# Convolution stage done pair by pair instead of all four samples at once

### What does this kernel compute?

```python
# x (32, 64, 1024); per sample: grouped convolution (9 taps, 4 groups), context, bias
c = conv1d(x, weight, pad=4, groups=4) + (cond @ c_weight.T)[:, :, None] + bias[:, None]
# feed-forward with weights tiled four times along the input, and rank-2 terms
def qlora(v, wq, A, B): return v @ tile(wq, (1, 4)).T + 0.5 * (v @ A.T @ B.T)
x = x + qlora(silu(qlora(c, w1q, a1, b1)) * qlora(c, w3q, a3, b3), w2q, a2, b2)
# attention over 8 kernels from an MLP of cond (2 hidden layers, gelu), a 1x1 convolution by it
att = softmax(gelu(gelu(cond @ W0 + b0) @ W1 + b1) @ W2 + b2)
y = einsum(att @ W_k, x) + att @ bias_k
# router over 64 experts, the 8 largest weights
s = softmax(y @ router_weight.T + router_bias); w8 = s kept where in its top 8
x = x + y * sum(w8) + w8 @ expert_bias
```

### What does the change do?

Fold, turning of x, convolution, turning back and rounding each run once for each pair. x is laid out by pair and comes in four DMAs again, each with two quarters of one pair. The convolution's weights move from a DMA of their own into packB; the MLP's constants leave packA for a new packM, loaded behind packA and the rank-2 weights. Weight 0 comes in one DMA, ahead of ash. On TensorE the MLP's two matmuls and the attention move behind layer (0,3); on ScalarE the rounding of weight 1 moves ahead of the MLP's two Gelu steps. There are 62 warm-up matmuls for 72, then 4 and 8 for 16 and 8.

```diff
 WARM_TAIL = 6
-WARM = 72
-WARM_TURN = (16, 8, 0, 0)
+WARM = 62
+WARM_FOLD, WARM_OUT = 4, 8
...
 
-FA, NA = fields([("W0", HIDC), ("W1", HIDC), ("W2", KEXP), ("b0", 1), ("b1", 1), ("b2", KEXP),
-                 ("zlo", 1), ("blo", 1), ("wtail", 1), ("rem", 1), ("z2lo", 1),
-                 ("cwT", CH), ("cbias", 1), ("conv", STEPS * CH)])
-FB, NB = fields([("condT", NS), ("cwT2", 2 * CH), ("cbias2", 2), ("both", YC), ("ident", P)])
+FA, NA = fields([("zlo", 1), ("blo", 1), ("wtail", 1), ("rem", 1), ("z2lo", 1), ("cwT", CH), ("cbias", 1), ("conv", STEPS * CH)])
+FB, NB = fields([("condT", NS), ("cwT2", 2 * CH), ("cbias2", 2), ("both", YC), ("ident", P), ("pairs", STEPS * CH)])
+FM, NM = fields([("W0", HIDC), ("W1", HIDC), ("W2", KEXP), ("b0", 1), ("b1", 1), ("b2", KEXP)])
...
-            for q in range(FOLD):
-                sp.dma_start(x8[:, q], x8_d[:, q]).then_inc(in_x[q], 16)
-            sp.dma_start(pairs[:], pairs_d).then_inc(in_pairs, 16)
+            for p in range(PAIRS):
+                for h in range(2):
+                    own = slice(2 * h, 2 * h + 2)
+                    sp.dma_start(x8[:, p, own], x8_d[:, p, own]).then_inc(in_x[p][h], 16)
+            load_w(0)
             sp.dma_start(ashT[:], ash_d).then_inc(in_ash, 16)
-            for e in range(2):
-                sp.dma_start(wraw[:, 0, own_w(e)], w_d[0][:, own_w(e)]).then_inc((in_w_half, in_w[0])[e], 16)
+            load_w(1)
             sp.dma_start(pa[:], packA).then_inc(in_a, 16)
-            load_w(1)
             sp.wait_ge(zero_lora, 1)
             for q in range(NQD):
                 sp.dma_start(braw[q * QD:q * QD + TERMS * LR], b_d[q]).then_inc(in_lora, 16)
+            sp.dma_start(pm[:], packM).then_inc(in_m, 16)
...
 
             def hidden_cond(n):
                 act.wait_ge(mlp_ps, n + 1)
-                act.activation((h1T, h2T)[n][:], ps[:, 4, n * NS:(n + 1) * NS], ACT.Gelu, bias=A(("b0", "b1")[n]))\
+                act.activation((h1T, h2T)[n][:], ps[:, 4, n * NS:(n + 1) * NS], ACT.Gelu, bias=M(("b0", "b1")[n]))\
...
             act.dma_start(pb[:], packB).then_inc(in_b, 16)
             act.wait_ge(ones_ok, 1)
             spark_of(0, ACT.Gelu)
-            for q in range(FOLD):
-                keep_xT(q)
-            act.wait_ge(in_w_half, 16)
+            keep_xT(0)
+            conv_out(0)
+            round_xs(0)
+            keep_xT(1)
+            conv_out(1)
+            act.wait_ge(in_w[0], 16)
             act.activation(wH[:, 0, own_w(0)], wraw[:, 0, own_w(0)], ACT.Copy).then_inc(wH_half, 1)
-            conv_out()
-            round_xs()
+            round_xs(1)
+            act.activation(wH[:, 0, own_w(1)], wraw[:, 0, own_w(1)], ACT.Copy).then_inc(wH_ok, 1)
             act.wait_ge(yT_ps, 1)
             act.activation(yst[:], ps[:, 6, 0:TOK], ACT.Copy).then_inc(yst_ok, 1)
-            act.wait_ge(in_w[0], 16)
-            act.activation(wH[:, 0, own_w(1)], wraw[:, 0, own_w(1)], ACT.Copy).then_inc(wH_ok, 1)
+            split_w(1)
+            act.wait_ge(in_m, 16)
             hidden_cond(0)
             hidden_cond(1)
             spark_of(2, ACT.Silu)
-            split_w(1)
...
-            def fold():
-                dve.wait_ge(in_x[0], 16)
-                dve.wait_ge(in_x[1], 16)
-                dve.tensor_tensor(qsum[:, 0], x8[:, 0], x8[:, 1], ALU.add).then_inc(folded, 1)
-                dve.wait_ge(in_x[2], 16)
-                dve.wait_ge(folded, 1)
-                dve.tensor_tensor(qsum[:, 1], qsum[:, 0], x8[:, 2], ALU.add).then_inc(folded, 1)
-                dve.wait_ge(in_x[3], 16)
-                dve.wait_ge(folded, 2)
-                dve.tensor_tensor(xf[:], qsum[:, 1], x8[:, 3], ALU.add).then_inc(folded, 1)
-            def conv_out():
-                dve.wait_ge(conv_ps, 1)
+            def fold(p):
+                for h in range(2):
+                    dve.wait_ge(in_x[p][h], 16)
+                    dve.tensor_tensor(qsum[:, p, h], x8[:, p, 2 * h], x8[:, p, 2 * h + 1], ALU.add).then_inc(folded, 1)
+                dve.wait_ge(folded, 3 * p + 2)
+                dve.tensor_tensor(xf[:, 2 * p:2 * p + 2], qsum[:, p, 0], qsum[:, p, 1], ALU.add).then_inc(folded, 1)
+            def conv_out(p):
+                dve.wait_ge(conv_ps, p + 1)
                 dve.wait_ge(cb_ok, 2)
-                by = cb8[:, 0].rearrange("p (n i) -> p n i", i=1).to_broadcast([P, PAIRS, P])
-                dve.tensor_tensor(cs[:, 0], ps[:, 0, 0:PAIRS * P].rearrange("p (n i) -> p n i", i=P), by, ALU.add).then_inc(cs_dve, 1)
+                dve.tensor_scalar(cs[:, p, 0], ps[:, conv_bank(p, 0), 0:P], cb8[:, 0, p:p + 1], None, ALU.add).then_inc(cs_dve, 1)
 
             def split_w(i):
                 dve.wait_ge(wH_ok, i + 1)
...
             dve.memset(ones[:], 1.0).then_inc(ones_ok, 1)
-            fold()
+            fold(0)
             dve.wait_ge(cb_ps, 1)
             for h in range(2):
-                dve.tensor_scalar(cb8[:, h], ps[:, 2, h * PAIRS:(h + 1) * PAIRS], B("cbias2")[:, h:h + 1], float(FOLD), ALU.add, ALU.mult)\
-                    .then_inc(cb_ok, 1)
+                dve.tensor_scalar(cb8[:, h], ps[:, 3, TOK + h * PAIRS:TOK + (h + 1) * PAIRS], B("cbias2")[:, h:h + 1], float(FOLD), ALU.add,
+                                  ALU.mult).then_inc(cb_ok, 1)
+            conv_out(0)
+            fold(1)
+            low_xs(0)
+            conv_out(1)
+            split_w_half(0, 0)
+            low_xs(1)
+            split_w_half(0, 1)
             dve.wait_ge(in_ash, 16)
             dve.tensor_reduce(partA[:], ashT[:, :, PAD:YC:TAPS].rearrange("p t r -> p r t"), AX.X, ALU.add).then_inc(partA_ok, 1)
-            conv_out()
...
                 else:
                     dve.tensor_copy(y2[0:LOW, a, :, :, 1:TAPS + 1], by).then_inc(y_ok, 1)
+            split_w_half(1, 0)
+            dve.wait_ge(in_a, 16)
             dve.wait_ge(sumA_ps, 1)
             dve.tensor_scalar(cbn[:], ps[:, 5, 40:40 + PAIRS], A("cbias"), None, ALU.add).then_inc(cbn_ok, 1)
...
@@ -641,7 +653,6 @@
                 .then_inc(cbz_step, 1)
             dve.wait_ge(cbz_step, 1)
             dve.tensor_scalar(cbz[:], cbz[:], SCALING, None, ALU.mult).then_inc(cbz_ok, 1)
-            split_w_half(1, 0)
...
-            def turn_x(q):
-                pe.wait_ge(in_x[q], 16)
-                for n in range(NS):
-                    ins = pe.transpose(ps[:, xT_bank(q), n * P:(n + 1) * P], x8[:, q, n, PAD // PHASE:PAD // PHASE + P], B("ident"))
-                ins.then_inc(turned_x, 1)
-            def conv():
-                pe.wait_ge(in_pairs, 16)
-                pe.wait_ge(folded, 3)
+            def turn_x(p):
+                for q in range(FOLD):
+                    if q % 2 == 0:
+                        pe.wait_ge(in_x[p][q // 2], 16)
+                    for n in range(2):
+                        at = (q % 2 * 2 + n) * P
+                        ins = pe.transpose(ps[:, xT_bank(p, q // 2), at:at + P], x8[:, p, q, n, PAD // PHASE:PAD // PHASE + P], B("ident"))
+                    if q % 2:
+                        ins.then_inc(turned_x, 1)
+            def conv(p):
+                pe.wait_ge(folded, 3 * p + 3)
+                if p:
+                    pe.wait_ge(cb_ok, 2)
                 for j in range(STEPS):
-                    for k in range(2):
+                    for n in range(2):
                         for h in range(2):
-                            ins = pe.matmul(ps[halves[k], h, 0:PAIRS * P].rearrange("p (n i) -> p n i", i=P), pairs[halves[h], j, :],
-                                            xf[halves[h], k * PAIRS:(k + 1) * PAIRS, j:j + P], start=(j == 0), stop=(j == STEPS - 1),
-                                            skip_group_check=True)
+                            ins = pe.matmul(ps[halves[n], conv_bank(p, h), 0:P], pair_w[halves[h], j, :], xf[halves[h], 2 * p + n, j:j + P],
+                                            start=(j == 0), stop=(j == STEPS - 1), skip_group_check=True)
...
-            def turn_conv():
-                to = ps[:, 3, :].rearrange("p (t k n h w) -> p h n k t w", t=PHASE, k=2, n=PAIRS, h=2)
+            def turn_conv(p):
+                pe.wait_ge(xT_ok, 2)
+                to = ps[:, turned_bank(p), 0:TOK].rearrange("p (t n h w) -> p h n t w", t=PHASE, n=2, h=2)
                 for h in range(2):
                     if h == 0:
-                        pe.wait_ge(cs_dve, 1)
+                        pe.wait_ge(cs_dve, p + 1)
                     else:
-                        pe.wait_ge(cs_act, PAIRS)
-                    for n in range(PAIRS):
-                        ins = pe.matmul(to[:, h, n], cs[:, h, n, :], B("ident").rearrange("p (k t w) -> p k t w", k=2, t=PHASE),
-                                        start=True, stop=True, is_transpose=True, skip_group_check=True)
+                        pe.wait_ge(cs_act, p + 1)
```

(134 more changed lines are left out.)

### What did one profiled run look like?

The page is one execution under the profiler, slowest core; times in us unless marked ns, Lnnn a source line. Parts: engine busy times, 40 slices in busy tenths (PEclk is TensorE's granted clock), DMA queues, the critical chain, the costliest instruction groups (busy, mean ns, idle before and its releaser), DMA issues.

```text
span 92.6 us, 1871 instructions; the slowest of 8 cores (91.7 to 92.6 us)
## 1 busy us (share of the span) xinstructions
PE 84.7 (91%) x752; PEld 72.7 (78%) x752; DVE 60.2 (65%) x124; ACT 46.7 (50%) x90; POOL 11.9 (13%) x22
## 2 busy tenths in 40 slices
PE   5999999998989999999999999999999999997600
PEld 5999856987879899899998966767577898896400
DVE  0006543639998999999979979793449006775930
ACT  4102755495599977979975579000000564136200
POOL 7200000003000000000000000198880000000000
PEclk9999999999999999999999999999999999999995
DMA  1999999999999999999710000000000000014041
GB/s 15 254 194 257 309 307 260 344 402 381 337 308 342 347 342 317 350 343 329 258 62 0 0 0 0 0 0 7 0 0 0 0 0 0 0 54 173 0 167 66
DMA packets 5440, 15.11 MB, mean 163 GB/s; under 512 B 772, under 2 KB 1288, under 8 KB 5432
## 3 DMA queue, kind: packets, MB, share of 16 engines
q1 hardware_dynamic: 5288, 14.84, 49.8%
q10 hardware_dynamic: 144, 0.15, 0.6%
HBM read 13.94 MB, written 1.05 MB: 162 GB/s over the span
## 4 chain that ended last, share of the span: by engine, by line
issue 40%; PE 16%; DMA 14%; SPq 12%; POOL 9%; DVE 3%; DVEq 1%; ACT 1%; POOLq 0%
DMA pc<-packC 14%; PE ps L914 4%; POOL mixed L338 3%; SPq L279 3%; POOL mixed L340 3%; SPq L294 2%; POOL mixed L342 2%; PE ps L936 2%; SPq L285 2%; PE ps L891 1%; SPq L289 1%; PE ps L967 1%; POOL agg L345 1%; PE ps L893 1%; PE ps L892 1%
## 5 line engine op out<-in xcount | busy, mean ns | idle before, releaser
L838 PE MATMUL ps<-xsH,wL 128*128 128x256 f32 x88 | 23.5, 290 | 0.7 <-DVE wL L523 0.4
L839 PE MATMUL ps<-xsH,wH 128*128 128x256 f32 x88 | 22.4, 278 | 0.0
L838 PEld LDWEIGHTS ps<-xsH,wL 128*128 128x128 f32 x88 | 16.5, 188 | 2.1 <-DVE wL L523 0.6
L844 PE MATMUL ps<-xsL,wH 128*128 128x256 f32 x88 | 17.3, 278 | 0.0
L839 PEld LDWEIGHTS ps<-xsH,wH 128*128 128x128 f32 x88 | 16.5, 188 | 0.0
L844 PEld LDWEIGHTS ps<-xsL,wH 128*128 128x128 f32 x88 | 13.3, 188 | 0.0
L523 DVE TENSOR_TENSOR wL<-wraw,wH 128x1024 fp32r<-128x1024 f32 x9 | 11.0, 1221 | 0.9 <-ACT wH L391 0.9
L404 ACT ACTIVATE hr<-ps 128x256 f32<-128x256 f32 x22 | 8.0, 380 | 5.5 <-PE ps L844 4.7
L429 ACT ACTIVATE flT<-ps 128x512 f32<-128x512 f32 (+1 forms) x5 | 2.5, 509 | 16.1 <-PE ps L914 16.0
L391 ACT ACTIVATE wH<-wraw 128x1024 fp32r<-128x1024 f32 x10 | 10.5, 1052 | 0.0
L738 PE MATMUL ps<-warm 128*128 128x128 bf16 x102 | 8.1, 251 | 1.0 <-POOL warm L322 1.0
(11 more groups left out here) (149 smaller groups left out, 137.0 us busy)
## 6 DMA issues: line engine op xcount, KB each, us to landing
wraw<-w SPq DMA_DIRECT2D x10, 512.0 KB, 12.7
w2raw<-w SPq DMA_DIRECT2D x7, 512.0 KB, 18.3
x<-x SPq DMA_DIRECT2D x4, 264.0 KB, 6.1
xn<-xn SPq DMA_DIRECT2D x2, 512.0 KB, 18.8
out<-fl SPq DMA_DIRECT2D x3, 256.0 KB, 2.3
pc<-packC SPq DMA_DIRECT2D x1, 596.0 KB, 12.9
wraw<-w SPq DMA_DIRECT2D x2, 256.0 KB, 8.6
ebn<-eb SPq DMA_DIRECT2D x1, 512.0 KB, 18.4
```

Of the source, the lines that this page charges most:

```text
L838: pe.matmul(to, lo, xsH[:, f], start=(f == 0 and m == 0 and not last), stop=False, skip_group_check=True)
L839: pe.matmul(to, hi, xsH[:, f], start=False, stop=False, skip_group_check=True)
L844: ins = pe.matmul(to, wH[:, i % WRING, at:at + P], xsL[:, f], start=False, stop=(last and f == FT - 1), skip_group_check=True)
```

### How fast was the old version?

| what | value |
| --- | --- |
| time, median of 2 runs | 94.99 us (94.58 to 95.39) |
| the profiled execution: its own time, its span | 94.39 us, 92.6 us |
| busy share of the span: TensorE, VectorE, ScalarE | 91%, 65%, 50% |
| TensorE warm-up matmuls (line 738), from | 0.99 us |
| first transpose of x, all four: 264 KB each, median issue to landing | 7.21 us, 6.1 us |
| packB (149 KB), pairs (160 KB): issue to landing | 4.3 us, 7.5 us |
| starts of layer (0,0), (0,1), (0,2), (0,3) | 15.40, 16.86, 18.32, 20.14 us |
| starts of layer (1,0), (1,1) | 21.48, 22.18 us |
| mean granted TensorE clock of the cores | 0.983 to 0.996 |

### What happened to the run time?

Slower: a run takes 4.5% more time than it did.

The changed kernel takes 99.52 us (median of 11 runs, 98.95 to 101.2) where the kernel before takes 95.23 us (10 runs, 94.53 to 96.5) beside it: the ratio is 1.0454, with a 95% interval of 1.0407 to 1.05. It is slower by 4.3 us, outside the range of the prediction.

The account below looks back on a forecast made before the run. TensorE was taken as the limit from the first layer, at 15.4 us, until near the end. The kernel before, 94.99 us, plus 1.7 us for layer (2,0) starting later gave 96.7 us, range 95.3 to 98.0.

Parts of the forecast that it names:

- The delay: Before layer (2,0): the MLP's later second hidden step holds up bH, BT and zT; start at 27.8 us, not 26.06 us.
- What the idle time does to the clock: Behind TensorE's wait before layer (2,0): the prediction entered no clock term, only the wait's 1.7 us.
- the wait of 1.7 us: Behind layer (1,3): TensorE waits, layer (2,0) starts late, and nothing later has slack to give the 1.7 us back.
- The gain at the start: Before layer (0,0): pairing the convolution brings its start to 15.1 us, a gain of only 0.3 us.
- the path: Before layer (0,0): behind the last piece of x, some 0.8 us later, only pair 1's convolution stands, about 1.3 us.
- The opposite case: At the start: overlapping pairs start the layers near 13.5 us, the MLP's chain moves up; 94.8 us or a little less.

Follow-up runs that it names:

- the kernel with 0.8 to 0.9 us of idle time: Changed kernel with ScalarE's rounding of the rank-2 weights moved ahead of the MLP's Gelu steps, VectorE's order left as it was: 96.29 us, ratio 1.0126.

### Why the prediction missed

The main cause of the measured slowdown is the MLP's later place in the engines' orders. It costs twice, once in waiting and once in clock. With this reordering alone, put into the kernel before, the time went from 95.02 to 98.85 us. With the rounding of the rank-2 weights and BT taken out from behind the MLP, and the rest of the change left in, it was 94.76 us, where the changed kernel takes 99.52 us.

- **The delay, right.** The prediction said that ScalarE, working in order, would come to the rounding of the rank-2 weights (bH) only behind the MLP's Gelu steps, and that BT, zT and the rest of weight 2 would follow late. The interval between the starts of layers (0,0) and (2,0) was forecast at 12.7 us (27.8 less 15.1) and measured at 12.66 us (before: 10.75 us), with TensorE idle for 2.7 us in front of the rank-2 matmuls. Both parts of the forecast hold on core 0: the second Gelu ended 6.3 us behind layer (0,0), as forecast, and layer (2,0) started 6.44 us behind that, where 6.4 us were forecast. This interval alone is 1.9 us of the slowdown. The Trainium skill ("PSUM — Partial Sum Buffer", section "Engine vs sequencer instructions") calls the queues of ScalarE, VectorE and GpSimd strict FIFO. The trace agrees: ScalarE sat idle for 3.70 us in front of the first Gelu, with bH behind it in its list. bH's data were there in time: moved ahead of the Gelu steps, it ran from 18.95 us on one core, where it had run from 24.09 us.
- **What the idle time does to the clock, missing.** This is the main step that failed. The prediction ended its sum with the wait of 1.7 us and put what follows a wait at nothing, without a reason. In the profiled execution of the changed kernel the granted clock fell to 1.2 GHz on all eight cores, on three while TensorE idled for those 2.7 us and on five in the 1.6 us behind them. It stayed there for 3.4 us on five cores and for 6.8 us on three, although TensorE was busy again. The stretch from layer (2,0) to the last VectorE instruction grew from 63.0 to 65.0 us on the mean of the cores. With part of the idle time filled by warm-up matmuls and the wait left as it was, that stretch was 63.2 us and the time 98.23 us. This is the term whose absence put the time outside the range. The Trainium skill ("TensorE: Matmul & The Clock Gate", section "Terms") puts the penalty of a low clock at its duration times the missing share of the pulses. Here that is half of 3.4 us, an estimate of 1.7 us, and the trace agrees: against the 63.0 us of before the five cores lost 1.4 to 1.8 us. On the other three, 5.2 to 5.5 us of the 6.8 us lie behind the start of layer (2,0); half of that is 2.6 to 2.8 us, and they lost 2.4 to 2.8 us.
- **The gain at the start, wrong.** Layer (0,0) was forecast at 15.1 us, 0.3 us earlier. It came at 16.06 us on the mean of the cores, 0.3 us later (15.75 us before), and spread from 14.7 to 17.2 us where it had spread from 15.4 to 16.2 us. By the traces, pairing did not shorten TensorE's row of work: from the first context matmul to layer (0,0) it takes 8.4 us on the two best cores (mean of all 9.0 us), where it took 8.5 us on four (mean 8.7 us). Two convolutions of 1.32 us replace one of 2.39 us, and pair 1's x is turned behind all of pair 0 (11.76 us on core 0). TensorE waited for pair 0's x on two cores (1.1 and 0.6 us), for ash, now behind weight 0, on three (0.2 to 1.3 us), and for packB, now 309 KB, on four (0.6 to 1.4 us, all ahead of the first context matmul). The waits for x and ash come to 0.5 us on the mean of the cores between the first context matmul and layer (0,0), where waits for loads and for VectorE in that stretch came to 0.1 us before; without them the row takes 8.6 us in both kernels. Which load costs how much was not tried apart. The step that failed is the path: only pair 1's convolution was to stand behind the last piece of x, made 0.8 us later by packB's larger load. TensorE waited for pair 1's x on no core (VectorE did on one, for 0.2 us); when that piece was there, TensorE was still busy with pair 0. The first context matmul, which needs packB, started at 7.0 us on the mean in both kernels.
- **The opposite case, that an earlier first layer would pay for the later MLP, did not occur.** It needed the first layers at 13.5 us, and no core came before 14.7 us.

The sum on the mean of the cores: 0.3 us (start) and 1.9 us (wait) and 2.0 us (clock) make 4.2 us, where 4.3 us were measured.

### What carries over to other kernels?

Before moving a small step to a later place in one engine's list, follow what stands behind it in every list it blocks. Here two Gelu steps of 0.26 us and a copy of 0.15 us held up the preparation of the main loop. When a forecast contains idle time on TensorE in mid-kernel, enter what the clock does afterwards as a second term: here a gap of 2.7 us cost 1.9 us in waiting and 2.0 us more in clock. Where a wait cannot be removed, matmuls that do nothing useful in the gap can give a part of that second term back (1.3 us here, since the time is that of the slowest core and one core still lost its clock). And halving a stage shortened nothing here, since TensorE does both halves and was busy with the first when the second's data were there.

### What did the hardware show that was not expected?

- In mid-kernel the low clock came in two lengths only, 3.4 us and 6.8 us. Behind idle times of 2.69 to 2.75 us it came on all 16 profiled cores (two kernels), on three of them during the idle time and on 13 only when TensorE had been busy again for 0.3 to 2.4 us. Behind idle times of 0.8 to 0.9 us with nothing added it came on none of the 8 profiled cores, and with 32 warm-up matmuls ahead of an idle time of 0.94 us on one of 8. That is one execution of each kernel, and no limit can be read from it. In the three other executions of the kernel with 0.8 to 0.9 us of idle time, 8 of 24 cores have a mean granted clock of 0.974 to 0.976, as cores with one such low stretch have in the traces (0.967 to 0.977); where the low clock lay in them is not known.
- A warm-up matmul takes 61 ns in the middle of the kernel (1.96 us for 32). At the start of the changed kernel, 62 of them take 5.01 us, and their pace changes on the way: core 0 has 12 matmul records between 3 and 4 us and 21 between 4 and 5 us, although the granted clock reads 1.00 in both. What sets the pace there is not shown.
